# Another order of projections, dummy matmuls and vector work in the first attention stage of a decoder kernel

## The edit

All of it lies in the first stage. The v projections of both batches become whole (two tiles in a row) and go to banks 6 and 7. On TensorE the batch-1 variance moves behind batch 0's k projection, and batch 1's k projection ahead of batch 0's gate projection; the dummy matmuls are given other counts and banks. On ScalarE the square of the batch-1 norm moves ahead of the two functions that make the inverse decay, its root behind batch 0's k evictions; batch 1's k evictions move ahead of batch 0's gates, and its v eviction from behind ln3's square to behind its own gates. On VectorE the centring of batch 1 moves ahead of batch 0's convolution, the first floor behind three of batch 1's four taps and the second floor ahead of batch 0's scans; `shift`, `bind` and batch 0's `fade` become one helper, `states`.

```diff
@@ -318,8 +318,8 @@
     bank = lambda *i: [k.bank(j) for j in i]
     ln2 = Norm(k, Hn, r3, bank(2, 3), sq, tmp, "L0_attn_ln1_w", "L0_attn_ln1_b",
                put=[hpad[:, :, n, 3:] for n in range(B)], spare=k.bank(4))
-    ln3 = Norm(k, ao, r3, bank(6, 7), sq, tmp, spare=k.bank(1))
-    ln4 = Norm(k, r3, h2, bank(6, 7), sq, tmp, "L0_attn_ln2_w", "L0_attn_ln2_b", spare=k.bank(1))
+    ln3 = Norm(k, ao, r3, bank(6, 7), sq, tmp, spare=k.bank(2))
+    ln4 = Norm(k, r3, h2, bank(6, 7), sq, tmp, "L0_attn_ln2_w", "L0_attn_ln2_b", spare=k.bank(2))
     weights_in, cos_in, mlp_in = k.signals("dma", 3)
     qk, sumsq, v_, g_, o_, gated, upped, downed = k.signals("pe", 8)
     k_out, k_sq, v_out, inverse, n_log, n_inv, g_out, o_out, silu = k.signals("act", 9)
@@ -348,41 +348,38 @@
         ln2.mean(pe, 1, ln1.out(2), beats=9)
         pe.wait_ge(*weights_in(1))
         pe.wait_ge(*cos_in(2))
-        k.beat(k.bank(4), 15)
-        ln2.var(pe, 1)
+        k.beat(k.bank(4), 24)
         pe.wait_ge(*tap(8))
         enter(pe, "qk", 4, 0).then_inc(*qk.up())
-        project(pe, 6, W["v"], xc[0], 0)
+        ln2.var(pe, 1)
+        enter(pe, "v", 6, 0).then_inc(*v_.up())
         pe.wait_ge(*k_sq(1))
         magnitudes(pe, 0)
-        project(pe, 7, W["v"], xc[0], 1).then_inc(*v_.up())
+        pe.wait_ge(*k_out(1))
+        k.beat(k.bank(4), 8)
+        pe.wait_ge(*tap(16))
+        enter(pe, "qk", 4, 1).then_inc(*qk.up())
         pe.wait_ge(*ln2.logged(2))
         enter(pe, "g", 2, 0).then_inc(*g_.up())
-        pe.wait_ge(*k_out(1))
-        pe.wait_ge(*tap(16))
-        enter(pe, "qk", 4, 1).then_inc(*qk.up())
-        pe.wait_ge(*g_out(2))
-        enter(pe, "g", 2, 1).then_inc(*g_.up())
+        pe.wait_ge(*v_out(1))
+        enter(pe, "v", 6, 1).then_inc(*v_.up())
         pe.wait_ge(*k_sq(2))
         pe.wait_ge(*floored(1))
         magnitudes(pe, 1)
-        pe.wait_ge(*v_out(1))
-        k.beat(k.bank(7), 4)
+        pe.wait_ge(*g_out(2))
+        enter(pe, "g", 2, 1).then_inc(*g_.up())
         pe.wait_ge(*k_out(2))
+        k.beat(k.bank(4), 24)
         leave(pe, 0)
+        ln3.mean(pe, 0, o_out(1))
         pe.wait_ge(*g_out(4))
-        project(pe, 2, W["v"], xc[1], 0)
-        ln3.mean(pe, 0, o_out(1))
-        project(pe, 3, W["v"], xc[1], 1).then_inc(*v_.up())
-        pe.wait_ge(*floored(2))
-        ln3.var(pe, 0, beats=4)
+        ln3.var(pe, 0, beats=6)
         ln4.mean(pe, 0, x2_done(1), beats=14)
         ln4.var(pe, 0, beats=6)
         pe.wait_ge(*mlp_in(1))
         for n in range(B):
             if n == 0:
-                k.beat(k.bank(1), 12)
-                pe.wait_ge(*v_out(2))
+                k.beat(k.bank(2), 12)
             pe.wait_ge(*ln4.out(n + 1))
             for m in range(FC):
                 i = n * FC + m
@@ -445,24 +442,23 @@
         ln2.square(act, 0)
         ln2.root(act, 0)
         ln1.root(act, 1)
+        ln2.square(act, 1)
         act.wait_ge(*decay(8))
         act.activation(rdec, rdec, ACT.Ln).then_inc(*inverse.up())
         act.wait_ge(*inverse(1))
         act.activation(rdec, rdec, ACT.Exp, scale=-1.0).then_inc(*inverse.up())
-        ln2.square(act, 1)
+        keys(act, 0)
         ln2.root(act, 1)
-        keys(act, 0)
+        values(act, 0)
         unit(act, 0)
-        values(act, 0, 6)
+        keys(act, 1)
         act.preload_act_table(ACT.Sigmoid)
         gates(act, 0)
-        keys(act, 1)
         gates(act, 1)
         act.preload_act_table_set(LN_EXP)
         unit(act, 1)
         attended(act, 0)
         ln3.square(act, 0)
-        values(act, 1, 2)
         ln3.root(act, 0)
         ln4.square(act, 0)
         ln4.root(act, 0)
@@ -488,9 +484,9 @@
         act.activation(sq[b], ps, ACT.Square).then_inc(*k_sq.up())
         act.activation(kk[b], ps, ACT.Copy).then_inc(*k_out.up())
 
-    def values(act, b, bank):
+    def values(act, b):
         act.wait_ge(*v_(b + 1))
-        act.activation(v[b], k.ps[:, bank * S:(bank + 2) * S].rearrange("p (c s) -> p c s", c=DC), ACT.Copy).then_inc(*v_out.up())
+        act.activation(v[b], k.ps[:, 6 * S:8 * S].rearrange("p (c s) -> p c s", c=DC), ACT.Copy).then_inc(*v_out.up())
 
     def unit(act, b):
         act.wait_ge(*floored(b + 1))
@@ -502,6 +498,8 @@
         act.wait_ge(*g_(b + 1))
         for m in range(DC):
             act.activation(gate[b][:, m, :], k.bank(2 + m), ACT.Sigmoid, bias=k.col("L0_attn_g_b", m)).then_inc(*g_out.up())
+        if b == 0:
+            values(act, 1)
 
     def attended(act, b):
         act.wait_ge(*o_(b + 1))
@@ -536,36 +534,30 @@
         dve.tensor_scalar(rdec, dec, 1e-6, None, OP.add).then_inc(*decay.up())
         ln2.scale(dve, 0)
         ln1.scale(dve, 1)
+        ln2.centre(dve, 1)
         dve.wait_ge(*padded(1))
         dve.wait_ge(*ln2.out(1))
-        convolve(dve, 0, 0)
-        convolve(dve, 0, 1)
-        ln2.centre(dve, 1)
-        convolve(dve, 0, 2)
-        convolve(dve, 0, 3)
+        for j in range(4):
+            convolve(dve, 0, j)
         ln2.scale(dve, 1)
         dve.wait_ge(*ln2.out(2))
-        convolve(dve, 1, 0)
-        convolve(dve, 1, 1)
+        for j in range(3):
+            convolve(dve, 1, j)
         floor(dve, 0)
-        convolve(dve, 1, 2)
         convolve(dve, 1, 3)
         dve.wait_ge(*cos_in(2))
         to_unit(dve, 0)
-        dve.wait_ge(*inverse(2))
-        shift(dve, 0)
-        bind(dve, 0)
-        fade(dve, 0)
+        states(dve, 0)
+        floor(dve, 1)
         remember(dve, 0)
         recall(dve, 0)
-        floor(dve, 1)
         to_unit(dve, 1)
-        shift(dve, 1)
         ln3.centre(dve, 0)
-        fade(dve, 1)
-        bind(dve, 1)
+        states(dve, 1)
         ln3.scale(dve, 0)
         second(dve, 0)
+        dve.wait_ge(*g_out(4))
+        dve.tensor_tensor(gate[1], gate[1], dec, OP.mult).then_inc(*decayed.up())
         ln4.centre(dve, 0)
         remember(dve, 1)
         ln4.scale(dve, 0)
@@ -606,20 +598,19 @@
         dve.wait_ge(*n_inv(b + 1))
         dve.tensor_tensor(kk[b], kk[b], norm[b], OP.mult).then_inc(*khat.up())
 
-    def shift(dve, b):
+    def states(dve, b):
         dve.wait_ge(*khat(b + 1))
         dve.tensor_copy(cs[b][:, :, 0:1], cosT[:, :, 0:1])
         dve.tensor_tensor(cs[b][:, :, 1:S], cosT[:, :, 1:S], kk[b][:, :, 0:S - 1], OP.add).then_inc(*state.up())
+        dve.wait_ge(*v_out(b + 1))
         dve.wait_ge(*state(2 * b + 1))
+        dve.tensor_tensor(cs[b], cs[b], v[b], OP.mult).then_inc(*state.up())
+        if b == 0:
+            dve.wait_ge(*inverse(2))
         dve.tensor_tensor(kr[b], kk[b], rdec, OP.mult).then_inc(*kr_done.up())
-
-    def bind(dve, b):
-        dve.wait_ge(*v_out(b + 1))
-        dve.tensor_tensor(cs[b], cs[b], v[b], OP.mult).then_inc(*state.up())
-
-    def fade(dve, b):
-        dve.wait_ge(*g_out(2 * b + 2))
-        dve.tensor_tensor(gate[b], gate[b], dec, OP.mult).then_inc(*decayed.up())
+        if b == 0:
+            dve.wait_ge(*g_out(2))
+            dve.tensor_tensor(gate[0], gate[0], dec, OP.mult).then_inc(*decayed.up())
 
     def remember(dve, b):
         dve.wait_ge(*decayed(b + 1))
```

## The program it belongs to

```python
def _L0_attn_ref(x, ...):
    h = _ln(x, ln1_w, ln1_b)
    xc = conv_general_dilated(h, conv_w, ...)        # causal, 4 taps, one filter per feature
    qk = (xc @ qk_w.T).reshape(Bx, Tx, H, HDIM)
    k = qk / jnp.maximum(jnp.linalg.norm(qk, axis=-1, keepdims=True), 1e-12)
    q = k
    v = (xc @ v_w.T).reshape(...)
    g = jax.nn.sigmoid(xc @ g_w.T + g_b).reshape(...)
    ...
    path_a = v * rotors
    path_b = v * k_shift
    state = (path_a + path_b) * g
    decay = gamma ** t
    memory = jnp.cumsum(state * decay, axis=1) / (decay + 1e-06)
    out = jnp.real(memory * q).reshape(Bx, Tx, HD)
    attn_out = _ln(out @ o_w.T, onorm_w, onorm_b)
    x = x + gamma1 * attn_out
    h2 = _ln(x, ln2_w, ln2_b)
    mlp = jax.nn.silu(h2 @ gate_w.T) * (h2 @ up_w.T) @ down_w.T
    return x + gamma2 * mlp
...
x = x + _L0_attn_ref(_layernorm(x, axis=-1), ...)
```

## Where the time went without the edit

| what | value |
|---|---|
| median of 3 runs | 1806.87 us (1805.61 to 1811.18) |
| the profiled execution | 1811.18 us, span 1809.9 us |
| PE busy | 1650.4 us, 91% |
| DVE busy | 1051.2 us, 58% |
| ACT busy | 917.8 us, 51% |
| POOL busy | 426.3 us, 24% |
| 20 to 40 us: PE / DVE / ACT busy | 17.46 / 13.54 / 8.06 us, PEclk 1.00 |
| 40 to 60 us: PE / DVE / ACT busy | 20.00 / 17.68 / 11.77 us, PEclk 1.00 |
| 60 to 88 us: PE / DVE / ACT busy | 23.86 / 20.12 / 11.56 us, PEclk 1.00 |

### One profiled run, no edit

How to read it: one execution, slowest core, us unless ns; L and a number is a source line. 1 busy time by engine, 2 the same in 40 slices (tenths; PEclk the granted TensorE clock), 3 DMA queues, 4 the chain that set the end, 5 groups by cost and what they waited for, 6 DMA issues and landing times. The chain is left out here.

```text
span 1809.9 us, 22877 instructions
## 1 busy us (share of the span) xinstructions
PE 1650.4 (91%) x7719; PEld 850.3 (47%) x7721; DVE 1051.2 (58%) x2163; ACT 917.8 (51%) x1775; POOL 426.3 (24%) x530
## 2 busy tenths in 40 slices
PE   7999998979998789999888899999988898999997
PEld 3344454334665344344335455565534444554545
DVE  5722035583314668888935678888637735555525
ACT  3431214433333457777813778888632654555523
POOL 1000000000000145555401455555501111332300
PEclk9999999999999999999999799999999999999999
DMA  5000100001000000000106321111017402000000
GB/s 224 1 0 0 41 1 1 35 0 47 1 1 18 0 9 18 10 10 9 51 1 241 128 89 45 41 28 40 19 42 204 118 2 86 22 13 20 1 1 24
DMA packets 36666, 74.14 MB, mean 41 GB/s; under 512 B 4427, under 2 KB 23179, under 8 KB 35115
## 3 DMA queue, kind: packets, MB, share of 16 engines
q1 hardware_dynamic: 36550, 72.67, 12.4%
HBM read 55.78 MB, written 16.78 MB: 40 GB/s over the span
## 5 line engine op out<-in xcount | busy, mean ns | idle before, releaser
L2374 POOL TENSOR_TENSOR work<-work,arena_a 128x512 f32<-128x512 f32 x128 | 167.1, 1306 | 149.9 <-ACT work L2236 149.8
L2107 PE MATMUL ps<-identity,ctx_keys 128*128 128x128 f32 x1024 | 146.7, 283 | 16.2 <-ACT work L2236 9.5
L2326 DVE CUSTOM_DVE_ANT_0 ctx_keys<-ps,arena_b 128x1024 f32<-128x1024 f32 x128 | 154.9, 1212 | 4.1 <-ACT arena_b L2187 4.0
L2107 PEld LDWEIGHTS ps<-identity,ctx_keys 128*128 128x128 f32 x1024 | 119.0, 144 | 65.7 <-issue 18.2
L2218 ACT ACTIVATE ctx_keys<-ctx_keys,small 128x1024 f32<-128x1024 f32 x128 | 146.9, 1147 | 0.7 <-DVE small L2326 0.7
L2338 DVE TENSOR_TENSOR work<-ps,arena_a 128x512 f32<-128x512 f32 x128 | 88.0, 688 | 40.8 <-PE ps L2107 38.3
L3226 POOL TENSOR_SCALAR ctx_keys<-ctx_keys,small 128x128 f32<-128x128 f32 (+3 forms) x128 | 67.2, 539 | 173.9 <-DVE small L3149 173.9
L2236 ACT ACTIVATE work<-ps 128x512 f32<-128x512 f32 x128 | 76.4, 597 | 58.9 <-PE ps L2107 55.9
L1907 POOL TENSOR_SCALAR work<-work 128x1024 f32<-128x1024 int32 x64 | 66.7, 1042 | 112.5 <-DVE work L1860 112.1
L1706 PE MATMUL ps<-work 64*128 64x512 f32 x256 | 72.7, 644 | 16.8 <-DVE work L1860 14.6
L339 PE MATMUL ps<-work,arena_a 128*128 128x512 f32 x192 | 84.6, 593 | 1.8 <-DVE work L241 1.4
(11 more groups left out here) (400 smaller groups left out, 3425.4 us busy)
## 6 DMA issues: line engine op xcount, KB each, us to landing
work<-parts_k_L_xattn SPq DMA_DIRECT2D x15, 384.0 KB, 4.0
arena_b<-in_mask SPq DMA_DIRECT2D x2, 2048.0 KB, 7.6
arena_a<-in_groupT SPq DMA_DIRECT2D x2, 2048.0 KB, 13.5
head_weights<-in_w_L_xattn SPq DMA_DIRECT2D x8, 449.0 KB, 3.3
arena_a<-in_w_l_attn SPq DMA_DIRECT2D x1, 3072.0 KB, 14.6
head_weights<-in_w_L_attn SPq DMA_DIRECT2D x8, 384.0 KB, 3.1
work<-parts_q_L_attn SPq DMA_DIRECT2D x8, 384.0 KB, 4.6
work<-parts_k_L_attn SPq DMA_DIRECT2D x8, 384.0 KB, 5.2
```

Of the source, the lines that this page charges most:

```text
L2107: mm = pe.transpose(t_psum[z][:, kt * P:(kt + 1) * P], prob[i % NP][:, o:o + P], k.iden[:, :])
L2326: dve.tensor_tensor_reduce(prob[i % NP], s_psum[i % NS], NEG[:, b, qt, :], -1.0, BIG * 3e8, OP.add, OP.min, minmax[:, i % 8:i % 8 + 1]).th ...
L2374: pool.tensor_tensor(p, p, GT[:, b, 4:8, qt * P:(qt + 1) * P], OP.mult).then_inc(*weighed_pool.up())
```

## Measured

Slower: a run takes 0.96% more time than it did.

The changed kernel takes 1824.53 us (median of 4 runs, 1822.93 to 1826.87), the kernel before beside it 1807.67 us (4 runs, 1805.61 to 1811.18): ratio 1.0096, 95% interval 1.0077 to 1.0114, so 17 us slower. The profiled execution took 1823.4 us, a further one 1827.7 us.

A forecast was written before the change was run, and what follows sets the result against it. One chain through the first attention stage, from second norm to MLP, was taken to bound the kernel; its delays, with the MLP's input near 103.9 us instead of 87.8, gave +16 us on 1806.9, so 1823 us, range 1816 to 1828.

The forecast's parts named there:

- one chain: First attention stage: second norm, convolution, k, unit vectors, scans, output projection, two norms, MLP set its end; loss +16 us.
- The late norm: Batch-1 norm, first stage: root starts near 47.5 us, not 39.75; norm ends near 51.4, not 43.6.
- The order behind the norm: Batch 0's state: second floor ends near 71.0 us, recall 75.8 (was 61.6); output projection starts near 78.2, not 61.72.
- The step that missed: TensorE, first stage: the granted clock stays at 2.4 GHz and was expected to stay there with the dummies.
- The forecast's rival: Behind 62 us, old VectorE and TensorE waits outweigh the delay: about 1805 us; chances faster 0.04, within 0.3% 0.05.

## Review

### Why the prediction was right, and where one step missed

**What was forecast and what came.** The forecast was 1823 us (1816 to 1828), the sum of 16 us on one chain. Measured were 1824.5 us, 0.96% slower (0.77 to 1.14%). Inside the first stage the input of batch 0's MLP is ready at 105.50 us instead of 87.80, 17.7 us later; it was forecast at 103.9. From there to the end of batch 0's last residual update both kernels take 62 us. The total came within 1.5 us of the forecast partly by luck: the interval on the loss, 14 to 21 us, can't tell the forecast 16 from 17.7, and the missing 1.7 us shows only inside the stage.

**The main cause.** The new order makes each engine's queue hold batch 0's path behind work of batch 1, so that batch 0's output projection starts at 79.82 us instead of 61.72. Alone, the late norm of batch 1 delays the MLP's input by 6.6 us and the order behind that norm by 9.4 us; the last 1.7 us are a fall of TensorE's clock, which the whole change showed and neither half did. Apart from the products at the lower clock no instruction became dearer. With every engine serving its queue in order, a wait at the head of one is a wait for all that stands behind it. The Trainium skill, page "PSUM — Partial Sum Buffer", section "Engine vs sequencer instructions", calls the queues of ScalarE and VectorE strict FIFO and lets matmuls start and complete in program order. The trace agrees: the scans of batch 0, whose operands were ready at 68.8 us, stood behind a floor of batch 1 (the lower bound put on its squared k magnitudes) that waited for TensorE until 71.4 us.

**The late norm, forecast 7.8 us.** VectorE centres batch 1 before it convolves batch 0 and idles 2.1 us for the mean; TensorE makes the variance behind the k projection, ScalarE the root behind the k evictions. The norm's last piece started at 50.64 instead of 43.04 us, 7.6 us later: right. The late norm alone, in the kernel before, delays the MLP's input by 6.6 us; there TensorE fills most of its wait with batch 0's second v tile and gate product. That kernel takes 1816.8 us (0.45% slower, 0.30 to 0.60). With the norm alone put back in the changed kernel the input comes 8.3 us earlier, 1.7 of them the clock's, and the time is 1818.4 us (0.54% slower, 0.38 to 0.70).

**The order behind the norm.** The second floor was forecast to end at 71.0 us and the recall at 75.8 us; they ended at 72.6 and 77.3. The output projection was forecast at 78.2 us and started at 79.8. So each stood 1.6 us later than forecast, for the reason below, and the step from one to the next was right. The parts, by taking them out of the changed kernel one after another: 2.2 us for 24 dummies instead of 4 ahead of the output projection; 1.6 us for the second floor ahead of batch 0's scans; 3.4 us for batch 0's gates behind batch 1's k. With those three put back and the late norm left, the input is ready at 96.2 us and the kernel takes 1817.0 us (0.63% slower, 0.41 to 0.85). It stands 1.8 us behind the late norm alone. These 1.8 us are read from rows, no run takes them apart: about 1.0 us is the first floor taken behind three taps instead of two (batch 0's unit vectors are applied at 58.16 instead of 57.20 us), and 0.8 us is TensorE's queue. There batch 1's v projection, 3.6 us long, now stands ahead of batch 0's output projection instead of behind it, and the output projection starts 1.0 us after the recall has ended, 0.1 us after it with the late norm alone.

**The step that missed: the clock.** The forecast had the granted clock stay at 2.4 GHz in this stretch, with the dummies as its only reason, and put the cost at nothing. It did not stay. TensorE waited 3.31 us for batch 1's convolution with only 8 dummies ahead of the wait, the clock fell to 1.2 GHz from 58.6 to 62.0 us, and the three projections behind took 12.26 us where 10.57 us is their time at 2.4 GHz: 1.7 us. With dummies in both of TensorE's gaps (32 instead of 24 ahead of batch 0's k projection, 24 instead of 8 ahead of batch 1's) the fall is gone in the one execution profiled and the MLP's input is ready at 103.9 us, the time that the forecast's sum had given. The Trainium skill, page "TensorE: Matmul & The Clock Gate", section "What's actually happening", says that "the default state is throttled, and activity releases the throttle"; by that rule a wait of TensorE costs more than its length, and the trace agrees with 1.7 us behind 3.3 us of waiting. In two of six executions the clock fell behind the gap of 1.9 us ahead of batch 0's k projection too, so other executions of the changed kernel may pay for it more than once.

**The sum.** 6.6 (late norm) + 2.2 (dummies) + 1.6 (second floor) + 3.4 (gates) + 1.8 (first floor and TensorE's queue) + 1.7 (clock) = 17.3 us, of 17.7 measured in the stage. This is no independent check: the 1.8 is what was left over against the late norm alone, so the sum has to close but for the starts of the traces, which lie up to 0.44 us apart. The independent check is the part behind the norm: 2.2 + 1.6 + 3.4 + 1.8 = 9.0 us, against 9.4 measured with the norm alone put back. The shares depend on the order in which the parts are taken out: while 24 dummies end at 79.8 us, a recall that ends earlier starts nothing earlier, so putting back the second floor alone should bring nothing; no run shows it.

**The way to the other side.** The forecast's rival was that batch 1's v projection, no longer between the output projection and the norm behind it, would be worth more than the delays. In the kernel before, the centring of that norm (L207) stood here:

```profile
68.86 1.28 DVE L207 TENSOR_TENSOR work<-work,ps 128x512 f32<-128x512 f32 x2
```

From the start of the output projection to the centring it took 86.55 - 79.82 = 6.7 us after the change and 68.86 - 61.72 = 7.1 us before: 0.4 us gained, against 18.1 us by which the output projection came later.

### What to carry to other kernels

In hand-ordered streams, follow one batch's path through every queue and ask at each wait what of the other batch stands ahead of it: the loss of a new order is the difference of those waits, and here it could be added up from the rows to within 1.6 us (103.9 against 105.5 us). Put work that is ready (here the gate product) in front of a wait, not behind it, and count dummy matmuls as a queue entry in the way of real work: the 24 ahead of the output projection cost 2.2 us. Where a new order opens a gap on TensorE, price the clock too, not only the gap.

### What the runs showed of the hardware that was not expected

- A gap of 3.31 us on TensorE was followed by a fall to 1.2 GHz in all three profiled executions that had it (the changed kernel, the one with 4 dummies ahead of the output projection, and that one with the second floor behind the recall as well). The three projections behind it took 12.26 us each time, 10.57 us without a fall.
- A gap of 1.9 us, behind 24 dummies, was followed by a fall in two of the six profiled executions that had it, with the same TensorE instructions ahead of it in all: the projection behind it took 5.40 us in two and 3.70 us in four. The Trainium skill, page "TensorE: Matmul & The Clock Gate", section "What's actually happening", says of the window over which activity is watched that it is free-running and isn't reset when a kernel starts; that fits a gap that costs in one execution and not in the next, but no run here shows the monitor itself.
- Such a fall costs 1.7 us and moves everything behind it, so two profiled executions of nearly the same code can stand 1.7 us apart. A part of a microsecond or two has to be counted from the nearest unmoved instruction, not from the start of the trace.
